# GpSimd builds the table of the values in slot 13 instead of 8, and splits the third quarter's maxima ahead of the keys' features

## The edit

In every step but the prologue's, `build_v` is called in slot 13 instead of slot 8. In slot 12 `split_maxima` of the third quarter is called ahead of `split` of the keys' features, which is due in the same slot; where there are no features to split, it is called where it was.

```diff
-SPLIT_AT = (10, 12, 14)
+SPLIT_AT, BUILD_AT = (10, 12, 14), 13
@@
                         if slot in ROPE_AT:
                             k = ROPE_AT.index(slot)
                             rotate(pool, nc.gpsimd, ROPE_ORDER[k], rot_step, bA.plus(-1).count(9, 3 * k))
-                        if slot == ROPE_AT[-1]:
+                        if slot == 12 and bB.real:
+                            split_maxima(bB, 2, mb_count(step, "mt1"))
+                        if slot == BUILD_AT:
                             build_v(step, bA)
                         if slot in SPLIT_AT:
                             split(pool, nc.gpsimd, bA, SPLIT_AT.index(slot))
@@
-                    if slot in (12, 20) and bB.real:
-                        split_maxima(bB, slot // 8 + 1, mb_count(step, f"mt{slot // 8}"))
+                    if slot == 12 and bB.real and (first or not bA.real):
+                        split_maxima(bB, 2, mb_count(step, "mt1"))
+                    if slot == 20 and bB.real:
+                        split_maxima(bB, 3, mb_count(step, "mt2"))
```

## What the kernel has to compute

```python
q = q * cos + _rotate_half(q) * sin
k = k * cos + _rotate_half(k) * sin
scores = jnp.einsum('bhqd,bhkd->bhqk', q, k) * scale
attn = jax.nn.softmax(scores, axis=-1)
out = jnp.einsum('bhqk,bhkd->bhqd', attn, v)
x = _layernorm(x + out @ Wo.T)
h = jax.nn.silu(jnp.einsum('bsh,hi->bsi', x, w_gate)) * jnp.einsum('bsh,hi->bsi', x, w_up)
h_sparse = _sparsify_2to4(h)          # keep the 2 largest magnitudes of every 4
x = _layernorm(x + jnp.einsum('bsi,ih->bsh', h_sparse, w_down))
```

## The kernel as it stood

| | |
|---|---|
| time, median of 3 runs | 1075.46 us (1074.81 to 1075.92) |
| the profiled execution's own time | 1074.67 us |
| its span | 1072.8 us |
| PE busy | 1030.6 us (96%) |
| DVE busy | 905.0 us (84%) |
| ACT busy | 713.1 us (66%) |
| POOL busy | 501.2 us (47%) |
| chain that ended last | PE 77%, ACT 16%, issue 4%, DVE 2%, POOL 0% |

### Its profile

The page is one execution under the profiler, slowest core; times in us unless marked ns, Lnnn a source line. Parts: engine busy times, 40 slices in busy tenths (PEclk is TensorE's granted clock), DMA queues, the critical chain, the costliest instruction groups (busy, mean ns, idle before and its releaser), DMA issues.

```text
span 1072.8 us, 19748 instructions
## 1 busy us (share of the span) xinstructions
PE 1030.6 (96%) x7205; PEld 570.1 (53%) x7205; DVE 905.0 (84%) x1827; ACT 713.1 (66%) x1040; POOL 501.2 (47%) x756
## 2 busy tenths in 40 slices
PE   8988999999999999999999999999999999999997
PEld 6644455554545555455555545455554545455467
DVE  4977789898998989889898989889898988989267
ACT  3166677776777767776767767676676767676652
POOL 8432003745176533846157451865238361623325
PEclk9999999999999999999999999999999999999999
DMA  4003300130002200032001400033000410000000
GB/s 185 2 22 40 47 6 7 31 76 14 22 22 33 63 3 22 21 71 28 22 6 36 77 2 22 21 44 54 1 22 5 79 17 21 3 4 19 2 20 22
DMA packets 21138, 32.58 MB, mean 30 GB/s; under 512 B 3312, under 2 KB 12656, under 8 KB 20656
## 3 DMA queue, kind: packets, MB, share of 16 engines
q1 hardware_dynamic: 20896, 31.17, 13.9%
q10 hardware_dynamic: 144, 0.13, 0.0%
HBM read 12.29 MB, written 4.19 MB: 15 GB/s over the span
## 4 chain that ended last, share of the span: by engine, by line
PE 77%; ACT 16%; issue 4%; DVE 2%; POOL 0%; DMA 0%; SPq 0%; ACTq 0%; POOLq 0%; DVEq 0%
PE ps_s L643 21%; ACT prob L945 14%; PE ps_o L659 13%; PE ma L763 10%; PE ma L751 7%; PE ma L752 5%; PE ma L753 5%; PE mb L704 3%; PE ma L737 3%; PE ps_m L629 2%; PE ma L608 1%; PE mb L719 1%; PE mb L688 1%; PE mb L675 1%; PE mb L725 1%
## 5 line engine op out<-in xcount | busy, mean ns | idle before, releaser
L1119 DVE TENSOR_REDUCE row_max<-ps_m 128x1 f32<-128x512 f32 x1024 | 661.1, 682 | 103.8 <-PE ps_m L629 101.2
L945 ACT ACTIVATE prob<-ps_s 128x1024 f32<-128x1024 f32 x512 | 525.1, 1026 | 268.6 <-PE ps_s L643 258.7
L643 PE MATMUL ps_s<-q_stack,k_stack 26*128 26x512 f32 x1024 | 264.9, 494 | 27.6 <-ACT prob L945 20.3
L659 PE MATMUL ps_o<-prob,v_aug 128*32 128x512 f32 x2048 | 272.7, 605 | 0.0
L643 PEld LDWEIGHTS ps_s<-q_stack,k_stack 26*128 26x128 f32 x1024 | 103.4, 181 | 305.3 <-ACT prob L945 249.4
L629 PE MATMUL ps_m<-k_stack,q_stack 24*128 24x512 f32 x1024 | 256.8, 494 | 1.0 <-DVE row_max L1119 0.6
L751 PE MATMUL ma<-feat_rest,wgu_sb 128*128 128x256 f32 x472 | 144.6, 306 | 1.7 <-issue 1.7
L752 PE MATMUL ma<-feat_high,wgu_sb 128*128 128x256 f32 x472 | 132.3, 280 | 0.0
L753 PE MATMUL ma<-feat_high,wgu_sb 128*128 128x256 f32 x472 | 132.1, 280 | 0.0
L763 PE MATMUL ma<-wd_sb,hid 128*128 128x256 f32 x448 | 115.4, 395 | 0.0
L751 PEld LDWEIGHTS ma<-feat_rest,wgu_sb 128*128 128x128 f32 x472 | 88.6, 188 | 31.3 <-DVE hid L1163 18.3
(11 more groups left out here) (200 smaller groups left out, 1230.4 us busy)
## 6 DMA issues: line engine op xcount, KB each, us to landing
q_stack<-feat_hi SPq DMA_DIRECT2D x112, 64.0 KB
xT_sb<-in_xT SPq DMA_DIRECT2D x8, 512.0 KB, 3.7
xr<-in_x SPq DMA_DIRECT2D x16, 256.0 KB, 2.9
out<-xr SPq DMA_DIRECT2D x15, 256.0 KB, 2.2
q_stack<-feat_lo SPq DMA_DIRECT2D x56, 64.0 KB
k_stack<-feat_hi SPq DMA_DIRECT2D x56, 32.0 KB
prob<-in_wg SPq DMA_DIRECT2D x1, 1024.0 KB, 5.2
prob<-in_wu SPq DMA_DIRECT2D x1, 1024.0 KB, 7.2
```

Source lines behind the costliest of these rows:

```text
L643: mm = nc.tensor.matmul(ps_s[:, n % 2, :], k_stack[b.parity][rows, g // GROUPS, kt * P:(kt + 1) * P], q_stack[b.parity][rows, place:place ...
L659: mm = nc.tensor.matmul(ps_o[32 * at:32 * at + 32, :], v_aug[b.parity][:, kt, g, :], prob[:, (4 * quad + i) % 8, :], start=(quad % 8 == 0) ...
L945: nc.scalar.activation(prob[:, at:at + 2, :], ps_s[:, :, :], ACT.Exp, scale=SCALE).then_inc(exp_done, 1)
L1119: nc.vector.tensor_reduce(row_max[:, q % 2, qt % 2, g, place % 4:place % 4 + 1], ps_m[:, max_bank(b, n), :], AX.X, ALU.max).then_inc(maxed, 1)
```

## Timing with the edit

Run time stayed within half a per cent, down by 0.43%.

| | before | after |
|---|---|---|
| time, median | 1075.01 us (6 runs, 1074.81 to 1075.92) | 1070.21 us (6 runs, 1069.99 to 1072.10) |
| the profiled execution's own time | 1074.67 us | 1072.10 us |
| its span | 1072.8 us | 1070.3 us |
| PE busy | 1030.6 us | 1030.2 us |
| POOL busy | 501.2 us | 502.5 us |

The ratio after to before is 0.9957, with a 95% interval of 0.9944 to 0.9970: 0.43% faster, 4.8 us by the medians. TensorE's busy time is the same within 0.4 us, so what went is idle time.

What follows compares the result with a forecast made beforehand. TensorE, busy for 96% of the span, was taken to bound the kernel. From 1075.5 us, 4.0 us of gaps plus 0.5 for overlap less 0.3 for VectorE, 4.2 us, gave 1071.3 us, range 1069.9 to 1074.0.

Steps and rivals of the forecast that it cites:

- TensorE's gap in slot 10: Slot 10: TensorE idles 0.29 us because GpSimd copies the values' table before the feed-forward input's low part; 1.7 us in six gaps.
- the gap in slot 12: Slot 12: TensorE's transposes wait 0.29 us for maxima that GpSimd splits after the keys' features; 2.3 us in seven gaps.
- what is added: Keys' features come some 0.9 us later, ahead of transfers that wait anyway; the table falls into GpSimd's idle time.
- The sum: Recorded TensorE gaps to be closed: 1.7 us in six and 2.3 us in seven, 4.0 us.
- overlap: TensorE's matmuls overlap, so recorded gaps fall a little short of the real delay; 0.5 us allowed.
- VectorE: VectorE, nearly full in these slots, may take back part of the gain; 0.3 us taken off.
- The other side: Shifted slots delay VectorE's row maxima and gating; TensorE waits 0.5 us in 13 places, near 1078 us; chance of slower 0.05.

## Looking back

### Why the prediction was right

The kernel went from 1075.01 to 1070.21 us, 0.43% faster (interval 0.30% to 0.56%), because two gaps in TensorE's work were closed in each step, and TensorE, busy for 96% of the span, bounds the kernel. Each gap was a wait for a GpSimd result that stood behind less urgent work in GpSimd's own list. The forecast was 1071.3 us, from 1069.9 to 1074.0. It was reckoned from 1075.5 us, the median of the first three runs of the kernel before; by all six that kernel takes 1075.01 us, so about 0.5 us of the 1.1 us by which the forecast was high is the starting point, and 0.6 us the gain.

**That TensorE's gap in slot 10 came from the table's copies.** Right. With the table alone moved to slot 13 the kernel took 1073.04 us, and TensorE's 1.7 us of idle time in six places ahead of the first gate matmul was gone. With the copies made twice in the old place each of those gaps grew from 0.29 to 0.75 us, by the 0.46 us that a pair of copies holds GpSimd. The trace names nothing that ended these gaps; the doubling shows that it is GpSimd.

The engine works through its list in order: the part that TensorE was waiting for started at 454.98 us, behind copies whose reader comes only in the next step, and at 454.53 once they were gone from ahead of it. The Trainium skill, "PSUM — Partial Sum Buffer", section "Engine vs sequencer instructions", calls the queues of ScalarE, VectorE and GpSimd strict FIFO. The trace agrees with that for GpSimd.

**That the gap in slot 12 came from the split of the keys' features.** Right. With only the split of the maxima put ahead of that of the keys' features the kernel took 1072.26 us, and the 2.3 us of idle time in seven places ahead of the transposes were gone. The maxima were then ready at 465.01 us and the transposes started at 466.14 without a gap, which fits the forecast that the maxima would be about a microsecond early.

**That what is added lies off the path.** Right. The low part of the keys' features ended at 466.91 us instead of 466.22, while the first transfer of these features was issued at 468.78, still behind that of the maxima, and had been at 469.08 before. The copies in slot 13 fell into GpSimd's wait: leaving them out altogether gave 1070.60 us, no better.

**The size.** The sum was 4.0 us of recorded gaps, 0.5 us more for overlap, less 0.3 us for VectorE: 4.2 us. Measured were 4.8 us, and 4.73 us in the trace's seven stretches where the change acts. The overlap was put a little low: a full step gained 0.65 to 0.69 us where the two recorded gaps are 0.29 us each, because successive matmul rows overlap in the trace. The first gate matmul started 0.78 us after the row ahead of it (455.58 to 456.36 us) and now starts 0.43 us after it (455.58 to 456.01), 0.35 us sooner, while that row is listed with 0.49 us and so still covers part of the gap. For the seven stretches that is 0.7 us beyond the recorded 4.0, not 0.5. And VectorE took nothing back there: it still waited 0.54 us for TensorE's scores where it had waited 0.77 us before. The other stretches between successive transposes grew by 0.31 us together, so the trace's net gain is 4.42 us; that growth stood in every variant's trace (0.27 to 0.48 us), and its cause is open.

**The other side.** The shifted work could have fallen badly on VectorE and cost 0.5 us in 13 places. It didn't: TensorE's waits for row maxima had been 0.6 us in all, and stayed so. The 1078 us put on this case was mis-summed: 13 times 0.5 us on top of losing the gain is 1082 us from 1075.5, and 1078 us only if the 4.2 us are gained as well.

The two parts were independent. Alone they gained 2.76 and 1.97 us in the stretches concerned, together 4.73.

### What to carry to other kernels

On an engine that is half idle, the order of its list still matters: ask of each result which engine wants it, and when, and put work whose reader is far away behind what a bounding engine wants next. Look for gaps of the bounding engine that repeat at one line in every step, even a few tenths of a microsecond each and even where the trace doesn't name what ended them, and compare their ends with the ends of the other engines' results. The Trainium skill, "Perfetto Trace Analysis", section "Optimization Strategy", says that consistent bubbles can mean too few buffers for the next tile; here both were closed with every buffer left as it was, by the order of another engine's list.

### What the runs showed of the hardware

A wait of TensorE for a semaphore of GpSimd stood in the trace as "issue", with nothing named that ended it, in all 13 places; the gate matmul started 0.09 us after GpSimd's result ended (456.27 to 456.36 us).

Some of GpSimd's operations start before the listed end of the one ahead: a pair of copies started at 454.49 us behind an operation listed from 453.27 to 454.55, and a pair listed with 0.53 us held back what followed by 0.46 us.

The first loads can delay one execution by about 2 us and not the next: TensorE's first projection waited 2.1 us for them in one execution of the changed kernel, 0.7 us in that with the copies made twice, and 0.3 us in that without the table.
